# Every fourth output store issued in three parts, two of them after the preceding store has landed

**Profile.** How to read it: one execution, slowest core, us unless ns; L and a number is a source line. 1 busy time by engine, 2 the same in 40 slices (tenths; PEclk the granted TensorE clock), 3 DMA queues, 4 the chain that set the end, 5 groups by cost and what they waited for, 6 DMA issues and landing times.

```text
span 1335.8 us, 4072 instructions
## 1 busy us (share of the span) xinstructions
PE 376.9 (28%) x1552; PEld 297.5 (22%) x1552; DVE 1119.6 (84%) x256; ACT 79.3 (6%) x133; POOL 0.7 (0%) x6
## 2 busy tenths in 40 slices
PE   6333223222323232223232222223231223232300
PEld 4222222211222221222222222222221222222200
DVE  7999989777998987698989768989977689989890
ACT  2000000000000000000000000000000000000000
POOL 0000000000000000000000000000000000000000
PEclk9555555555555555555555555555555555555555
DMA  9999999999999999999999999999999999999997
GB/s 393 435 428 437 431 434 430 428 427 432 434 430 437 429 426 430 430 427 439 434 428 428 424 429 436 430 434 430 435 417 427 436 435 428 438 428 435 427 438 334
DMA packets 23346, 571.21 MB, mean 428 GB/s; under 512 B 2592, under 2 KB 2592, under 8 KB 2848
## 3 DMA queue, kind: packets, MB, share of 16 engines
q1 hardware_dynamic: 19872, 545.79, 95.2%
q10 hardware_dynamic: 3456, 25.17, 4.5%
HBM read 34.08 MB, written 536.87 MB: 427 GB/s over the span
## 4 chain that ended last, share of the span: by engine, by line
DMA 70%; DVE 25%; issue 1%; DVEq 0%; PE 0%; ACT 0%; SPq 0%
DMA out_dram<-products 70%; DVE products L213 25%; DMA a_in<-in_r_inputs_A_dram 0%; DVEq L40 0%; PE proj L178 0%; PE t_psum L166 0%; DVEq L207 0%; ACT a_t L131 0%; SPq L91 0%; DVEq L203 0%
## 5 line engine op out<-in xcount | busy, mean ns | idle before, releaser
L213 DVE TENSOR_TENSOR products<-proj,b_in 128x4096 f32<-128x4096 f32 x256 | 1119.6, 4419 | 185.7 <-DMA out_dram<-products 171.4
L178 PE MATMUL proj<-w_t,a_t 64*128 64x64 f32 x1024 | 247.0, 419 | 887.4 <-DVE products L213 883.4
L178 PEld LDWEIGHTS proj<-w_t,a_t 64*128 64x128 f32 x1024 | 226.8, 323 | 941.5 <-issue 940.2
L131 ACT COPY a_t<-t_psum 64x512 f32<-64x512 f32 x128 | 74.2, 580 | 1174.5 <-PE t_psum L166 1174.5
L166 PE MATMUL t_psum<-ident,a_in 128*64 128x128 f32 x512 | 135.1, 419 | 0.6 <-DMA a_in<-in_r_inputs_A_dram 0.6
L166 PEld LDWEIGHTS t_psum<-ident,a_in 128*64 128x64 f32 x512 | 68.3, 158 | 25.1 <-DMA a_in<-in_r_inputs_A_dram 1.0
L159 PE MATMUL w_psum<-ident,products 128*64 128x128 f32 x16 | 3.8, 417 | 3.7 <-DMA products<-in_L_rec_W_dram 3.7
L121 ACT COPY w_t<-w_psum 64x512 f32<-64x512 f32 x4 | 4.0, 1108 | 5.8 <-PE w_psum L159 5.8
L159 PEld LDWEIGHTS w_psum<-ident,products 128*64 128x64 f32 x16 | 2.5, 166 | 4.2 <-issue 3.6
L121 ACT ACT_TABLE_LOAD x1 | 1.3, 1283 | 0.7 <-PEq L226 0.7
L84 POOL TENSOR_SCALAR_AFFINE_SELECT ident<-ident 128x128 f32<-128x128 f32 x1 | 0.3, 294 | 0.2 <-POOL ident L82 0.2
## 6 DMA issues: line engine op xcount, KB each, us to landing
out_dram<-products SPq DMA_DIRECT2D x128, 4096.0 KB, 30.1
a_in<-in_r_inputs_A_dram ACTq DMA_DIRECT2D x12, 1024.0 KB, 40.8
b_in<-in_r_inputs_B_dram ACTq DMA_DIRECT2D x12, 1024.0 KB, 51.8
a_in<-in_r_inputs_A_dram SPq DMA_DIRECT2D x4, 1024.0 KB, 11.1
b_in<-in_r_inputs_B_dram SPq DMA_DIRECT2D x4, 1024.0 KB, 13.1
products<-in_L_rec_W_dram SPq DMA_DIRECT2D x2, 256.0 KB, 3.9
```

Of the source, the lines that this page charges most:

```text
L131: nc.scalar.copy(a_t[:, k % 2, :], t_psum[k % 2][:]).then_inc(a_copied, 1)
L178: last = nc.tensor.matmul(proj[g % PROJ_SLOTS][:, q * E:(q + 1) * E], a_t[:, g % 2, q * P:(q + 1) * P], w_t[:, g * GROUP + q, :], start=Tr ...
L213: nc.vector.tensor_tensor(o, p_part, b_all, ALU.mult).then_inc(multiplied, 1)
```

**Old kernel.**

| | before |
|---|---|
| measured time, median of three runs | 1336.3 us (1335.87 to 1337.27) |
| the profiled execution: its time, its span | 1337.59 us, 1335.8 us |
| VectorE busy | 1119.6 us (84%) |
| TensorE matmul busy | 376.9 us (28%) |
| ScalarE busy | 79.3 us (6%) |
| DMA moved | 571.21 MB, mean 428 GB/s |
| of it written to HBM | 536.87 MB |
| chain that ended last | DMA of the stores 70%, VectorE's multiplies 25% |

**Reference program.**

```python
# inputs_A, inputs_B: (2048, 32, 64) float32;  W: (32, 64, 64) float32
proj = jnp.einsum('bfe,fde->bfd', inputs_A, W)
p = proj[:, :, None, :] * inputs_B[:, None, :, :]
return p.reshape(2048, 32 * 32, 64)        # 537 MB of float32
```

**Change tried.** Stores 0 and those of slots 1 to 3 stay as they were. From store 4 on, each store of slot 0 is issued as rows 0, 4, 8, ... first (32 rows, 1 MB). SyncE then waits until the preceding store, that of slot 3, has landed, which is 16 increments of its semaphore, one from each engine. After that it issues the odd rows (64 rows, 2 MB) and rows 2, 6, 10, ... (32 rows, 1 MB). The counts waited for on slot 0's semaphore follow: a split store adds 48.

```diff
--- before.py
+++ after.py
@@ -57,6 +57,9 @@
         def w_in(g, r):
             col = (g * W_RUN + r) * E
             return products[:, OUT_SLOTS - 1, col:col + E]
+
+        def landed(slot, stores):
+            return 16 * stores if slot > 0 else 16 + 48 * (stores - 1)
 
         w_psum = [pb(f"w_psum{i}", [E, BANK]) for i in range(2)]
         t_psum = [pb(f"t_psum{i}", [E, BANK]) for i in range(2)]
@@ -107,10 +110,16 @@
 
             for k in range(STORES):
                 sp.wait_ge(multiplied, (k + 1) * OPS)
-                sp.dma_start(out_dram[k // GROUPS, k % GROUPS, :, :],
-                             products[:, k % OUT_SLOTS, :]).then_inc(stored[k % OUT_SLOTS], 16)
-            for s in range(OUT_SLOTS):
-                sp.wait_ge(stored[s], 16 * len(range(s, STORES, OUT_SLOTS)))
+                n, c, slot = k // GROUPS, k % GROUPS, k % OUT_SLOTS
+                if slot > 0 or k == 0:
+                    sp.dma_start(out_dram[n, c, :, :], products[:, slot, :]).then_inc(stored[slot], 16)
+                else:
+                    sp.dma_start(out_dram[n, c, 0:P:4, :], products[0:P:4, slot, :]).then_inc(stored[slot], 16)
+                    sp.wait_ge(stored[OUT_SLOTS - 1], 16 * (k // OUT_SLOTS))
+                    sp.dma_start(out_dram[n, c, 1:P:2, :], products[1:P:2, slot, :]).then_inc(stored[slot], 16)
+                    sp.dma_start(out_dram[n, c, 2:P:4, :], products[2:P:4, slot, :]).then_inc(stored[slot], 16)
+            for slot in range(OUT_SLOTS):
+                sp.wait_ge(stored[slot], landed(slot, len(range(slot, STORES, OUT_SLOTS))))
 
         @block.scalar
         def _(act):
@@ -204,7 +213,7 @@
                     if k == OUT_SLOTS - 1:
                         dve.wait_ge(w_transposed, W_PARTS * W_BANKS)
                     if k >= OUT_SLOTS:
-                        dve.wait_ge(stored[slot], 16 * (k // OUT_SLOTS))
+                        dve.wait_ge(stored[slot], landed(slot, k // OUT_SLOTS))
                     for q in range(OPS):
                         p_part = proj[g % PROJ_SLOTS][:, q * FIELDS * E:(q + 1) * FIELDS * E].rearrange(
                             "p (r f e) -> p r f e", f=1, e=E).to_broadcast([P, FIELDS, F, E])
```

**After the run.** New time over old: 1.0135, so slower.

The changed kernel takes 1353.8 us (median of four runs, 1353.04 to 1355.8) against 1336.18 us before: 17.6 us more, a ratio of 1.0135 with a 95% interval of 1.0123 to 1.0147. The profiled execution took 1353.04 us, its span is 1351.2 us, 15.4 us above that of before.

A forecast was written before the change was run, and what follows sets the result against it. The prediction took the DMA engines to bound the kernel from about 100 us on. With 2 us lost in 31 rounds and nothing gained at the end, 1336.3 + 2 gave 1338 us, range 1329 to 1354.

The forecast's parts named there:

- The DMA engines bound the kernel: From about 100 us on, the DMA engines' share is 1.00 at 430 to 431 GB/s, so they set the time.
- VectorE has slots enough: While a store of slot 0 is held back, VectorE has three other slots in hand.
- The quarter store: At each of 31 waits, the slowest engine still holds a quarter store, 9.76 / 4 = 2.44 us of work.
- the way round: At each wait: landing reported, SyncE woken, issue, first data; put at 2.4 us, from 2.8 us for the fastest small load.
- the estimate for waking SyncE: Within the 2.4 us from landing to new data, some 0.2 us was added for waking SyncE.
- the slowest engine runs dry: At each wait only this counts; 2.4 us against 2.44 loses an estimated 0.06 us, 2 us in 31 rounds.
- the tail: Last 36 us, share 0.79: the mean engine ends some 7.6 us ahead of the last; holding early engines back gains nothing.
- The strongest way to slower: At each wait, 3.1 us to new data leaves the last engine 0.65 us empty: 20 us, 1356 us; slower overall had 0.37.

**Why the prediction was wrong.**

The main cause is the wait itself, and what it does to delays of single DMA engines. With the store split in three but no wait, the kernel took 1337.6 us; with the wait it took 1353.8. Before the change an engine that was held up fell behind and the 15 others went on; the kernel ended with the latest of them. With the wait all 16 are brought together once in four stores, and each round (of four stores; there are 31) lasts as long as its latest engine. The fetch of 16 KB of instructions for TensorE, which takes one of the 16 DMA engines for about 0.9 us, is the delay that counts here: the 11 rounds with a fetch were 14.6 us longer in sum than before, the 20 others 0.6. With TensorE's program cut so that 4 fetches were left of 12, the waits kept, the time fell by 10.1 us to 1343.7; doubled to 24 fetches it rose by 9.4 to 1363.2. The same cut without the wait brought nothing (1338.4 against 1336.2). Doubling it without the wait cost 7.1 us (1343.3); there rounds with and without a fetch were alike and one engine ended 5.8 us after all others, and what set it back is open.

Point by point:

- *The DMA engines bound the kernel, and VectorE has slots enough.* Right. Rounds of four stores with neither an instruction fetch nor a load of new inputs take 38.6 to 39.6 us before and 38.6 to 39.1 after.
- *The quarter store, 2.44 us of work, covers the way round from a landing to new data, estimated at 2.4 us.* Right in what it says, wrong in size. With the whole store behind the wait, and so nothing queued to cover it, such an undisturbed round took 1.69 us more (40.39 against 38.70), so that is the way round. The 0.2 us in the estimate for waking SyncE rests on no row: in the changed kernel SyncE's issue starts 0.01 to 0.02 us after the last landing. The Trainium skill (DMA: Bandwidth & Descriptors, Anatomy of one DMA — SWDGE (gpsimd) path) puts the fixed cost of a transfer on GpSimd's path at about 2.0 us. No run here issues a transfer from GpSimd, so none tests that figure; the 1.69 us are SyncE's.
- *What counts is whether the slowest engine runs dry, so nearly nothing is lost: 2 us in 31 rounds.* This step failed: it put delays of the other engines at nothing, and 17.6 us were lost. It spoke of "the slowest engine" as if it were one and the same throughout. Had it been, holding the others back would have cost nothing. But before the change the rounds with a fetch were mostly no longer than the rest (38.72 to 38.89 us in five of seven), so the engine then delayed was as a rule not the one that was last. After the change each round with a fetch costs about 1.3 us. What the sum lacked is the latest of 16 in each round instead of the latest of 16 over the whole run. The mean engine's last landing moved from 1329.4 to 1350.7 us.
- *What is gained at the tail is nothing, since the late engine does not speed up.* Half right. The engines did end together, the mean one 0.1 us ahead of the last instead of 5.9 (5.9 by the landings; the forecast read 7.6 from the share). That is no gain on its own, but it belongs in the sum: the mean engine's 21.3 us, less 5.8 us of tail, are the 15.5 us between the two profiled executions' last landings.
- *The strongest way to slower, a way round of 3.1 us, gave 1356 us.* Close to 1353.8 by chance. Each round would have been longer by the same 0.65 us; in fact undisturbed rounds lose nothing and rounds with a fetch lose double that.

The Trainium skill (DMA: Bandwidth & Descriptors, Why a DMA increments its semaphore by 16 and not by 1) says that the engines of one transfer finish independently and that only the full count means all has landed. The trace agrees: by the last store of the kernel before, the earliest engine had landed its part 9.6 us ahead of the latest. A wait for the full count in the middle of a stream is a meeting point of all 16, and that is what the forecast should have read from it.

**What to carry to other kernels.**

Here a wait for a landing between two transfers of a busy queue brought all DMA engines together in each round, and the delay of any one of them was paid by all; without it the kernel pays only what the latest engine collects over the whole run. Covering the way round (1.69 us from a landing to new data) with queued work was not enough. By these numbers the queued work must also cover how far the engines are apart: 2.44 us of it less 1.69 leaves 0.75, against the 1.5 to 1.9 us by which the last engine landed after the mean one in rounds with an instruction fetch. That more queued work, a half store ahead of the wait instead of a quarter, would win the time back was not tried. Before adding such a wait, look whether rounds with odd traffic (instruction fetches, loads) are longer than others; where they are not, as before this change, slack between the engines may be absorbing it.

**What the runs showed of the hardware.**

- Instructions are fetched over the DMA engines that carry the data (during a fetch 15 data packets were under way instead of 16), and the number of 16 KB fetches follows the length of TensorE's program: 4, 12 and 24 for 944, 3104 and 6176 matmuls and weight loads. One such packet holds an engine for about 0.9 us (0.7% of 16 engines in a window of 8 us), yet with the engines aligned a round with a fetch and no load of inputs takes 40.0 to 40.5 us and one with neither usually 38.7. Where the rest comes from is open.
- The 16 engines drift apart in a free-running stream of equal shares: by the end the earliest was 9.6 us ahead of the latest in the kernel before, 14.4 us with TensorE's program doubled and 10.4 us with it cut to 4 fetches. The delays of different engines did not even out, and with 4 fetches the drift was no smaller, so these fetches are not its main source; what is, stays open.
